# Reordered first transfers, a changed ScalarE order, and unread TensorE products at a phase boundary

### What is the reference?

```python
def L0_attn_a(x):                      # on layernorm(x), result added to x
    h = layernorm(x, ln1_g, ln1_b)
    h = h + mamba_mixer(rmsnorm(h, rms_w), ...)   # xi, z -> conv -> silu -> dt, B, C -> scan -> * silu(z) -> out_proj
    x = x + h
    h2 = layernorm(x, ln2_g, ln2_b)
    return x + (relu(h2 @ ffn_w1 + ffn_b1) @ ffn_w2 + ffn_b2)

def L0_ffn(x):                         # over the eight batches, twice
    for xt in x:
        ft = sigmoid(xt @ wf.T + c @ uf.T + bf)
        it = sigmoid(xt @ wi.T + c @ ui.T + bi)
        gt = tanh(xt @ wc.T + c @ uc.T + bc)
        c = ft * c + it * gt
    return tanh(x @ wo.T + c @ uo.T + bo)

x = x + L0_attn_a(_layernorm(x)); x = x + L0_ffn(_layernorm(x))
x = x + L0_attn_b(_layernorm(x)); x = x + L0_ffn(_layernorm(x))
```

### Which lines change?

The issue order of the first transfers is changed: the recurrent weights `uh` and `uo` go alone before the round trip of batch 0 through DRAM, with a semaphore of their own, and `w1`, `w2`, `wx`, `wo` behind it; the store of the time steps goes ahead of the loads of B and C, and the second of these and the load of batch 2 behind the time steps' loads. In ScalarE's order, `gate_i` of the first half moves behind `back_apply`, two of the four first `back_relu` move one unit earlier, and `mid_delta` moves from unit 8 to unit 7. TensorE gets products that nobody reads: 10 behind the last product of the first phase, 18 behind the first values' projection, and one of half width ahead of each of 15 first scores.

```diff
@@ -288,7 +288,7 @@
         second.close()
 
 
-        w_small, w_mamba, w_ffn, w_gate, w_att = (sem(f"w_{n}") for n in ("small", "mamba", "ffn", "gate", "att"))
+        w_small, w_mamba, w_ffn, w_state, w_gate, w_att = (sem(f"w_{n}") for n in ("small", "mamba", "ffn", "state", "gate", "att"))
         dve_own, act_own, pool_own = sem("dve_own"), sem("act_own"), sem("pool_own")
         set_bias, set_A, exp_A, set_pool, c_init = (sem(n) for n in ("set_bias", "set_A", "exp_A", "set_pool", "c_init"))
         x_in, xh_sent = [sem(f"x_in{i}") for i in range(2)], [sem(f"xh_sent{i}") for i in range(4)]
@@ -375,8 +375,6 @@
             def more_weights():
                 e.dma_start(w1, kn(t_in["w1"])).then_inc(w_ffn, 16)
                 e.dma_start(w2, kn(t_in["w2"])).then_inc(w_ffn, 16)
-                e.dma_start(uh, kn(t_in["uh"])).then_inc(w_gate, 16)
-                e.dma_start(uo, kn(t_in["uo"])).then_inc(w_gate, 16)
                 e.dma_start(wx, kn(t_in["wx"])).then_inc(w_gate, 16)
                 e.dma_start(wo, kn(t_in["wo"])).then_inc(w_gate, 16)
 
@@ -407,22 +405,24 @@
 
                 e.wait_ge(xh_ok, 1)
                 e.dma_start(rows_of(xh_dram[0]), x_front).then_inc(xh_sent[0], 16)
-                more_weights()
-                e.wait_ge(xh_sent[0], 16)
-                e.dma_start(x_front, x_tile(2)).then_inc(x_in[0], 16)
+                e.dma_start(uh, kn(t_in["uh"])).then_inc(w_state, 16)
+                e.dma_start(uo, kn(t_in["uo"])).then_inc(w_state, 16)
                 ring_out(e, "xp", 0, 0)
                 e.dma_start(bc_dram[0], dbc[RANK:NR, :]).then_inc(bc_sent[0], 16)
-                bc_load(0, 0)
-                bc_load(0, 1)
                 dd_first = dd_dram[0].rearrange("(f p) c t -> p f c t", p=P)
                 e.wait_ge(du_half, 1)
                 e.dma_start(dd_first[:, 0], dd_out[:, 0]).then_inc(dd_half, 16)
                 e.wait_ge(du_ok, 1)
                 e.dma_start(dd_first[:, 1], dd_out[:, 1]).then_inc(dd_sent, 16)
+                bc_load(0, 0)
                 for j in range(4):
                     dd_load(0, j)
+                bc_load(0, 1)
+                e.wait_ge(xh_sent[0], 16)
+                e.dma_start(x_front, x_tile(2)).then_inc(x_in[0], 16)
                 e.wait_ge(xh_ok, 2)
                 e.dma_start(rows_of(xh_dram[1]), x_back).then_inc(xh_sent[1], 16)
+                more_weights()
 
             first_batches()
             for i in range(NB + 2):
@@ -641,7 +641,7 @@
             for f in range(NF):
                 first_delta(f)
             first_sum(1)
-            e.wait_ge(w_gate, 64)
+            e.wait_ge(w_state, 32)
             e.tensor_scalar(uh, uh, 0.5, None, ALU.mult).then_inc(set_gate, 1)
             e.tensor_scalar(uo, uo, 0.5, None, ALU.mult).then_inc(set_gate, 1)
             first_bx()
@@ -894,20 +894,22 @@
                     if u == 3 and mid:
                         silu_z(i + 1)
                         silu_x(i + 1)
-                    if u == 3 and gate:
-                        gate_i(i - 2, 0)
                     if u == 3 and back:
                         back_apply(i - 1)
                     if u == 3 and gate:
+                        gate_i(i - 2, 0)
                         gate_i(i - 2, 1)
                     if u == 4 and back:
                         back_turned(i - 1)
                     if u == 6 and mid:
                         mid_dbc(i + 1)
+                    if u == 6 and back:
+                        back_relu(i - 1, 0)
+                        back_relu(i - 1, 1)
                     if u == 7 and back:
-                        for c in range(4):
-                            back_relu(i - 1, c)
-                    if u == 8 and mid:
+                        back_relu(i - 1, 2)
+                        back_relu(i - 1, 3)
+                    if u == 7 and mid:
                         for f in range(NF):
                             mid_delta(i + 1, f)
                     if u == 8 and back:
@@ -1154,7 +1156,7 @@
 
             def gate_xwo(b):
                 if b == 0:
-                    e.wait_ge(w_gate, 64)
+                    e.wait_ge(w_gate, 32)
                 ring_out(e, "gturn", b, 1)
                 for u in range(2):
                     ring_free(e, "xwo", b, u)
@@ -1940,10 +1942,16 @@
                 for u in range(2):
                     token_product(bank(banks[u]), u, c_state, uo).then_inc(cuo_pe, 1)
 
+            def stay_warm(to, n, width=L):
+
+                for _ in range(n):
+                    e.matmul(to[:, 0:width], ident, uo.rearrange("p k d -> p (k d)")[:, 0:width], start=True, stop=True)
+
             ring_out(e, "gf", NB - 1, 1)
             final_state((0, 1))
             ring_free(e, "xwo", NB - 1, 1)
             token_product(ring("xwo", NB - 1, 1), 1, feat(X0), wo).then_inc(r_pe, 1)
+            stay_warm(bank(4), 10)
             e.wait_ge(set_k, 3)
             e.wait_ge(w_att, 64)
             used = Count(max_pe)
@@ -1958,6 +1966,8 @@
                 elif used.n == 0:
                     e.wait_ge(cuo_ok, 2)
                     ring_out(e, "xwo", NB - 1, 1)
+                if p == -2 and n > 0:
+                    stay_warm(score_bank(used.n), 1, L // 2)
                 used.up(e.matmul(score_bank(used.n), qp[u % 3][0:NROW, h, t * P:(t + 1) * P], kp[u % 3][0:NROW, h, :], start=True, stop=True))
 
             def max_turn(u):
@@ -2062,6 +2072,9 @@
                 b, odd = p // 2, p % 2
                 end, front, gate = 0 <= p - 1 < NU, odd and b + 2 < NB, 0 <= b - 1 < NB
                 for s in range(NSC):
+                    if p == -2 and s == 9:
+                        e.wait_ge(cuo_ok, 2)
+                        stay_warm(bank(0), 18)
                     if 0 <= p < NU:
                         shifted(p, s)
                     if scores_at(p, s):
```

### What did one profiled run look like?

One profiled execution on the slowest core, in us unless ns is written; L12 is line 12 of the kernel. 1 busy time (PEld: TensorE's weight loads), 2 busy tenths in 40 slices (PEclk: granted clock), 3 DMA queues, 4 the chain that ended last, 5 costly groups with the idle time before them and its releaser, 6 DMA issues.

```text
span 1545.7 us, 17326 instructions
## 1 busy us (share of the span) xinstructions
PE 1370.3 (89%) x5574; PEld 665.7 (43%) x5574; DVE 1130.0 (73%) x1814; ACT 858.3 (56%) x1488; POOL 645.9 (42%) x387
## 2 busy tenths in 40 slices
PE   6426899999999998999857989999999999999998
PEld 2103445545454635465432334443545444444444
DVE  4689888988988887960169778686868777776335
ACT  6566767676758573622213565656565656555633
POOL 2496978695959585830324121313131212100000
PEclk9657999999999999999966999999999999999999
DMA  6533343434251515111165333323143332330045
GB/s 207 197 137 122 129 145 129 136 110 151 83 192 54 194 50 184 55 41 31 38 149 124 70 83 84 83 63 101 46 104 77 89 76 63 77 70 2 29 142 171
DMA packets 93802, 158.04 MB, mean 102 GB/s; under 512 B 8608, under 2 KB 74720, under 8 KB 90592
## 3 DMA queue, kind: packets, MB, share of 16 engines
q1 hardware_dynamic: 93712, 156.94, 35.0%
HBM read 110.91 MB, written 46.01 MB: 102 GB/s over the span
## 4 chain that ended last, share of the span: by engine, by line
PE 57%; DVE 17%; issue 11%; POOL 7%; ACT 4%; DMA 3%; SPq 0%; POOLq 0%; ACTq 0%; DVEq 0%
PE psum L1068 20%; PE psum L2053 8%; PE psum L1987 7%; PE psum L1961 6%; PE psum L1976 5%; DVE mx L1450 5%; DVE psum L566 4%; PE psum L1931 4%; PE psum L1120 2%; POOL hb L1001 2%; PE psum L1093 1%; DVE hb L569 1%; DVE middle L549 1%; POOL x_back L1012 1%; ACT psum L792 1%
## 5 line engine op out<-in xcount | busy, mean ns | idle before, releaser
L1450 DVE TENSOR_REDUCE mx<-psum 128x1 f32<-128x512 f32 x512 | 344.1, 686 | 154.0 <-PE psum L1961 152.9
L1701 ACT ACTIVATE pw<-psum 128x512 f32<-128x512 f32 x512 | 302.1, 598 | 275.9 <-PE psum L1976 272.7
L1001 POOL TENSOR_TENSOR hb<-ddb,bcb 128x1024 f32<-128x1024 f32 x127 | 296.5, 2356 | 77.9 <-DVE middle L549 54.2
L566 DVE TENSOR_TENSOR_SCAN psum<-psum,hb 128x512 f32<-128x512 f32 x224 | 261.6, 1214 | 30.9 <-ACT psum L792 21.9
L1961 PE MATMUL psum<-kp,qp 96*128 96x512 bf16 x512 | 203.7, 403 | 31.7 <-DVE mx L1450 21.8
L792 ACT ACTIVATE psum<-ddb,A_neg 128x512 f32<-128x512 f32 x256 | 165.4, 682 | 100.5 <-DVE hb L569 78.7
L1976 PE MATMUL psum<-qp,kp 99*128 99x512 bf16 x512 | 197.2, 387 | 5.0 <-ACT pw L1701 4.3
L1869 POOL TENSOR_TENSOR rstd<-rstd,neg_half 128x4 f32<-128x4 f32 x16 | 16.3, 1017 | 414.2 <-DVE rstd L1435 414.2
L569 DVE TENSOR_TENSOR hb<-psum,bcb 128x1024 f32<-128x1024 f32 x112 | 137.2, 1225 | 3.9
L1068 PE MATMUL psum<-back,w 128*128 128x512 f32 x256 | 117.7, 605 | 17.3 <-ACT back L816 9.9
L1987 PE MATMUL psum<-pw,v_sb 128*32 128x512 f32 x1024 | 125.9, 609 | 0.5 <-ACT pw L1701 0.5
(11 more groups left out here) (214 smaller groups left out, 2091.0 us busy)
## 6 DMA issues: line engine op xcount, KB each, us to landing
ddb<-dd SPq DMA_DIRECT2D x64, 512.0 KB, 6.8
bcb<-bc SPq DMA_DIRECT2D x32, 512.0 KB, 6.3
parts<-parts_sb SPq DMA_DIRECT2D x96, 128.0 KB
qp<-parts SPq DMA_DIRECT2D x32, 256.0 KB, 7.7
dd<-dd_out SPq DMA_DIRECT2D x7, 1024.0 KB, 4.7
kp<-parts SPq DMA_DIRECT2D x16, 384.0 KB, 4.6
x_back<-x_dram SPq DMA_DIRECT2D x9, 512.0 KB, 7.4
xh_back<-xh SPq DMA_DIRECT2D x8, 512.0 KB, 3.7
```

Source lines behind the costliest of these rows:

```text
L566: e.tensor_tensor_scan(to[:, g, :], a[:, g, :], h[:, g, :], 0.0, ALU.mult, ALU.add).then_inc(scan_ok, 1)
L1001: e.tensor_tensor(hb[n % NHB], ddb[k % NSLOT][:, 1:2, :].to_broadcast([P, 2, L]), bcb[q][:, 0, :, :], ALU.mult).then_inc(bx_ok, 2 if n == ...
L1450: used.up(e.tensor_reduce(mx[u % 2][:, n:n + 1], score_bank(used.n), AXIS.X, ALU.max))
L1701: e.activation(pw[n % NPW], bank(5 + n % 2), ACT.Exp, scale=HD ** -0.5).then_inc(exp_ok, 1)
```

### How fast was the old version?

| what | value |
|---|---|
| time, median of 3 runs | 1546.99 us (1544.58 to 1549.55) |
| profiled execution, time and span | 1547.51 us, 1545.7 us |
| busy share PE, DVE, ACT, POOL | 89%, 73%, 56%, 42% |
| chain that ended last: PE, DVE, issue, POOL, ACT, DMA | 57%, 17%, 11%, 7%, 4%, 3% |
| granted TensorE clock, 750-780 us | 1.00 |
| granted TensorE clock, 780-790, 800-820, 840-850 us | 0.54, 0.50, 0.72 |
| TensorE pieces of the chain, 783-788, 820-827, 840-846 us | 4.0, 6.3, 4.7 us |
| the chain, 237-745 us | over 45% of it TensorE's products at line 1068 |

### Faster or slower?

The edit saved 1.2% of the run time.

The changed kernel takes 1528.71 us in the median (1527.87 to 1530.17); the kernel before takes 1547.88 us beside it. The ratio is 0.988, with a 95% interval of 0.9861 to 0.9899, so 15 to 22 us are won. The profiled execution spans 1528.3 us. The page of the kernel after has these lines; the second gives the granted clock in 40 slices, in tenths.

What follows compares the result with a forecast made beforehand. The prediction placed all three changes on the chain that sets the end, with TensorE the limit in the first phase's steady part. Terms of -7, -8 and -4 us sum to -19 us, giving 1528 us, between 1518 and 1539.

Steps and rivals of the forecast that it cites:

- the earlier start: At the kernel's start: time steps' store and load land near 42 us, units start some 7 us earlier, -7 us.
- the steady part of the first phase: TensorE's waits for ScalarE, 8.3 us for first activations and 5.0 us for time steps: 8 of 13 us won, -8 us.
- the phase boundary: Between the phases: unread products fill idle gaps and keep TensorE's clock up, 4 to 5 of possible 7.5 us, -4 us.
- the forecast's way to the other side: ScalarE delays the scan 2 us in seven iterations, 18 unread products run at half clock: some 20 us back, 1548 us.
- the length: At the boundary: the 18 unread products take 8.5 us, or 17 us at half clock.
- the worth of the clock: At the boundary: about 15 us of TensorE's chain work ran at half clock; 4 to 5 of possible 7.5 us won.

### Why was the prediction right, and where it was right by luck?

The prediction named -7 us for the earlier start, -8 us for the steady part of the first phase and -4 us for the phase boundary, in all -19 us, 1528 us. The measured time is 1528.71 us. The total was met by luck, because two large errors cancelled: in the two traces the first phase won 13.6 us behind its first scan instead of 8, and the boundary, up to the first score, lost 4.9 us instead of winning 4. With each part of the change alone the kernel is 17.7 us shorter (ScalarE's order), 6.5 us shorter (transfers) and 3.5 us longer (unread products), 20.7 us in all beside the measured 19.2 us.

**The main cause of the gain is ScalarE's new order in the first phase.** Alone it takes the kernel to 1529.56 us, a ratio of 0.9901 (0.9873 to 0.9928), and its trace shows 12.7 us won between the first scan and the last state. The forecast had the mechanism: TensorE sets the pace and pauses for ScalarE, 8.3 us for activations and 5.0 us for time steps in 237 to 700 us. The mis-sized step was counting only 8 of these 13 us, on the ground that ScalarE would then wait for TensorE and hold back the next decay factors. Both pauses went entirely, and the earlier reading did not hold up the scan, as the forecast's way to the other side had it (2 us in each iteration): an iteration takes 78.7 us instead of 81.65 us.

**The two pauses were not two independent gains.** TensorE's ring of PSUM buffers has three banks, and a product waits for the reading of the one three places before. With only the activations read earlier, TensorE arrives earlier at the product that needs the time steps' bank, whose reading still stands behind the next unit's decay factors: its pause grows from 1.0 to 2.9 us, the iteration stays at 81.6 us, and the kernel is slower (1552.88 us, ratio 1.0033; the loss lies outside the steady iterations and its cause is not shown). With only the time steps read earlier, that pause goes and the one for the activations stays: 80.4 us an iteration, 1542.23 us. Together they win more than the sum. The whole order also moves the gate's first half behind the norm, which was not tried by itself.

**The earlier start was nearly right.** The forecast said that the first loaded time steps would come near 42 us and that ScalarE's table load, done at 43.4 us, would end the wait; the first product was to start some 7 us earlier. The table load was done at 44.1 us, but the loads still ended the wait, at 45.17 us instead of 51.20 us, since the first took 7.95 us behind the loads of B and C. So 6.0 us were won in these two traces, and the new order of transfers alone gives 1540.82 us, a ratio of 0.996 (0.9946 to 0.9974, 4 to 8 us). The store of the time steps, behind four megabytes before, took 9.1 us to land in the median of its two halves and takes 2.8 us now. The Trainium skill, "DMA: Bandwidth & Descriptors", section "Queues, rings and completion order", says that each DMA engine takes the descriptors of a ring in order; these landing times agree with it.

**The boundary went the other way.** The forecast took 4 us as won, from the clock. Alone, the unread products make the kernel slower: 1550.82 us, ratio 1.0024 (1.0012 to 1.0036). Two steps failed. First, the length: the prediction put the 18 products at 8.5 us at full clock, 0.47 us each, since it read a row of four records in 1.88 us as four products. But a float32 product of 512 columns leaves two records of 0.43 us in the trace, as the count of 36 for 18 shows, and 18 take 15.5 us at full clock, in a gap of 9.5 us; the 10 take 8.6 us in a gap of 6.0 us. The turns (transposes) of the normed tokens stand behind the 10 in TensorE's list: they started 2.6 us after the norm's end instead of 0.15 us, and the first score came 4.9 us later after the last state than before. The Trainium skill, "FP8 and Floating Point Precision", section "TensorE Precision Notes", gives true FP32 four passes through the array; the trace agrees, with 0.86 us for a float32 product of 512 columns and 0.22 us from a bf16 score product of 512 columns to the product behind it (788.68 to 788.90 us), both at full clock. Second, the worth of the clock: the products between the norm and the first score do run at full clock (1.04 us for eight turns instead of 1.94 us), but the casts that stand between them take 2.35 us in both traces, and the way through DRAM is no shorter (from the last cast to the issue of the first queries' loads 4.0 us now, 3.3 us before). From the start of the turns to the issue of the first queries' loads it takes 9.94 us instead of 11.05 us, so the full clock won 1.1 us there. Behind the first scores the clock had fallen to 0.50 again, so the half-clock pieces of TensorE's work at 820 to 846 us of the old trace came back almost whole: the first of them, 7.55 us there from 819.16 us on, takes 7.22 us from 804.82 us on. With 5 and 8 unread products in place of 10 and 18 nothing waits for them up to the first score, but the products of the first queries ran at half clock again, and the kernel takes 1525.83 us, not less than the 1523.97 us without any.

**What stays open.** 2.8 us of the difference of the two traces lie between the first score and the fourth turn (transpose) of the maxima, where the code is the same but for the short products. Counted from the start of the norm's last step to that turn, so that the wait for the unread products is in it, the four traces with the old ScalarE order and no unread products take 148.7 to 149.2 us, the two with the new order and none 143.9 and 144.1 us. With the unread products it is 152.9 us in the old order and 150.9 us in the new, with the shorter row 149.9 us. So in these traces the unread products made this way 4 to 7 us longer, the 2.8 us are not shown to be a gain of theirs, and the shorter ways go with ScalarE's new order. How an order that ends with the first phase would reach so far is not shown. The dips of the granted clock in that stretch fall at other places in each trace, and chance is not ruled out: runs of the kernel before alone spread from 1542.07 to 1550.94 us, those under 1544 us at a mean granted clock of 0.950 to 0.952, those over 1548 us at 0.946 to 0.950. The 12.7 us of the first phase do not hang on this.

### What carries over to other kernels?

Where an engine that sets the pace pauses at two places on one ring of buffers, read the two as one chain: here the first reader moved earlier by itself only handed its pause to the next (0 us an iteration won), the second by itself won 1.3 us, and only both together won all (2.9 us). Work that nobody reads belongs into a gap only after its length has been counted from the trace's records, not from the lines of code, and only if the products that gain from the clock are most of the chain: here casts and a trip through DRAM were, full clock won 1.1 us of it, and the unread products alone made the kernel 2 to 6 us longer. A store that the first work waits for goes ahead of what nobody needs yet: here it landed after 2.8 us instead of 9.1 us, and the new order of transfers won 4 to 8 us.

### What was not expected of the hardware?

The granted clock is lost again quickly: in the kernel after it was 1.00 up to 798.6 us, with an unread product beside every score, 0.87 in the mean from there to 805 us, when scores alone ran with pauses of up to 1.1 us, and 0.50 in 805 to 810 us, though TensorE was busy throughout. With the shorter row of unread products it was at half behind the pause of 3.62 us before the first score, as the 0.61 us of that score against 0.38 us show. The Trainium skill, "TensorE: Matmul & The Clock Gate", section "What's actually happening", calls the throttled state the default, which activity releases; the trace agrees, with 0.50 where scores had run with pauses and 1.00 under the unread products.
